# Unused matrix products at the start of a fused attention and feed-forward kernel

## The chip, the cores and the metric

The kernel runs on one core of one Trainium2 chip. The metric is the device time of one execution in microseconds (us). Three runs of the kernel before took 323.07, 323.85 and 324.44 us; their median, 323.85 us, is what the changed kernel is compared with.

## The reference

The block is a pre-norm transformer layer on `x` of shape (4, 512, 128) in float32: attention with 16 heads of 8 and ALiBi slopes, and then a feed-forward part in which all 8 experts (hidden width 256) are summed and scaled by a gate.

```python
x = x + attn(layernorm(x), w_attn, b_attn, w_proj, b_proj)
x = x + ffn(layernorm(x), gate_w, gate_b, rms_w, w1, b1, w2, b2)

# attn, 16 heads of 8
q, k, v = split(x @ w_attn + b_attn)
scores = q @ k.T / sqrt(8) + slopes * key_position
attn = softmax(where(causal, scores, -inf))
y = (attn @ v) @ w_proj + b_proj

# ffn
logits = x @ gate_w.T + gate_b
logits = logits * rsqrt(mean(logits ** 2) + eps) * rms_w
g = top_1(softmax(logits / 0.5))
h = gelu(einsum("nd,edh->neh", x, w1) + b1)
out = (einsum("neh,ehd->ned", h, w2) + b2).sum(experts) * g / (g + 1e-6)
```

## The kernel before

**Tiling.** The four batches `b` are worked on one after the other, each as one tile of 512 tokens. The 16 heads of a batch are four sets `s` of four heads (`q`, the quads). Queries and keys of a set are stacked into operands of 128 rows (`q_stack`, `k_stack`): three high and low parts of each number, the ALiBi term, and the negative row maximum, so that one product gives the finished score less its maximum. Products are of the type fp32r, and numbers are split into a high and a low part to keep the accuracy (`split_product`, L683: three products in place of one).

**What a set needs.** First the row maxima: `max_unit` on TensorE (L718, product at L732) writes scores into one of three banks `v_ring`, and VectorE's `max_unit` (L1058, L1066) reduces them. `transpose_max` (L741) turns the maxima round, VectorE splits them into `m_hi` and `m_lo`, and SyncE copies these into `q_stack` by DMA (`load_max`, L386 to L390). Then `exp_unit` on TensorE (L744, products at L754 and L760) writes into one of three banks `a_ring`, ScalarE takes exponentials of them (L559), and `pv` (L779) multiplies them by the values. The maxima of the next set, the projections, the feed-forward products (L685 to L687 from `ffn1`, L847 from `ffn2`) and transposes are put between these at places that the tables `EARLY_PLAN`, `LATER_PLAN` and `STAGES` give. Every engine runs its program strictly in the order written; semaphores tie the engines together.

**The start, which the change touches.** This is a chain from engine to engine. SyncE loads x (L353), constants and weights. VectorE takes the statistics of x (`take_x`, L970), the inverse root (`root_x`), and normalises (`normalise_x`, L979). TensorE transposes the result (`transpose_x`, L690, L696), and VectorE splits the transpose into `xT_hi` and `xT_lo` (`take_xT`, L962, L963). TensorE projects the keys, the queries and the values (`project_qk(0, 1)`, `project_qk(0, 0)`, `project_v(0)`). VectorE adds the bias (`take_k`, L1038, and `take_q`), ScalarE makes the high parts (`split_high`, L600), GpSimd and VectorE the low parts. SyncE, ScalarE and GpSimd then send keys and queries into the stacks by DMA (`send_k`, L326, and `load_q`, L370). When `q_lo` has landed, TensorE starts on the maxima of set 0.

**SyncE's queue after that.** `load_k(0, 0, [3])` and `load_k(0, 1)` send ten pieces of `k_hi` (L326). The last eight wait for `k_constants(1)` on ScalarE (L609), which ScalarE begins after it has made `q_hi` and issued four key transfers of its own. Behind them stand `w_proj`, `w2` (1 MB, L408), the residual x (L358), x of batch 1 (L353), and then `load_max(0, 0)`.

TensorE's program starts like this:

```python
transpose_x(0)
project_qk(0, 1)
project_qk(0, 0)
project_v(0)
for k in range(UNITS):
    max_unit(0, 0, k)
transpose_max(0, 0)
```

`unused` is a bfloat16 buffer of 128 x 3 x 512 into which VectorE's `max_unit` writes results that nobody reads. `ffn_bank` is the PSUM bank of `ffn2`; its first product of a batch starts a new sum (`start=(m == 0)`).

Of the kernel before, what the change touches and what calls it, by code (L numbers as in the profile page):

```python
# [35 lines left out]
P = 128  # L36
# [62 lines left out]
def block_kernel(nc, x, w_attn, w_proj, w1, w2, columns, rows, consts, out):  # L99
# [20 lines left out]
    with ExitStack() as ctx:  # L120
        def sb(name, shape, dt=F32):
            return ctx.enter_context(nc.sbuf_tensor(name, shape, dt))

        def bank(name):
            return ctx.enter_context(nc.psum_tensor(name, [P, 512], F32))

        def sem(name):
            return ctx.enter_context(nc.semaphore(name))
# [54 lines left out]
        unused = sb("unused", [P, V_BANKS, T], BF16)  # L183
# [36 lines left out]
        ffn_bank = bank("ffn_bank")  # L220
# [3 lines left out]
        cst_loaded = sem("cst_loaded")  # L224
        mask_loaded = sem("mask_loaded")
        ident_set = sem("ident_set")
        wa_loaded = sem("wa_loaded")
        rows_loaded = sem("rows_loaded")
        wp_loaded = sem("wp_loaded")
# [432 lines left out]
        def _(pe):  # L662
# [3 lines left out]
            def v_bank():  # L666

                n = uses[0]
                uses[0] += 1
                if n >= V_BANKS:  # L670
                    pe.wait_ge(v_freed, n - V_BANKS + 1)
                return v_ring[n % V_BANKS]
# [10 lines left out]
            def split_product(dst, lhs, rhs):  # L683

                pe.matmul(dst, lhs[0], rhs[0], start=True, stop=False)  # L685
                pe.matmul(dst, lhs[0], rhs[1], start=False, stop=False)  # L686
                return pe.matmul(dst, lhs[1], rhs[0], start=False, stop=True)  # L687


            def transpose_x(b):  # L690
                pe.wait_ge(xn_ready, b + 1)
                if b == 0:
                    pe.wait_ge(ident_set, 1)
                dst = v_bank()
                for n in range(TB):
                    last = pe.transpose(dst[:, n * P:(n + 1) * P], xn[:, n, :], ident)  # L696
                last.then_inc(v_filled, 1)

            def project_qk(b, part):
                pe.wait_ge(xT_ready, b + 1)  # L700
                if b == 0:
                    pe.wait_ge(wa_split, 2)
                cols = slice(part * C, (part + 1) * C)
                dst = v_bank()
                split_product(dst[:], (w_attn_hi[:, cols], w_attn_lo[:, cols]),
                              (xT_hi[:], xT_lo[:])).then_inc(v_filled, 1)

            def project_v(b):
                cols = slice(2 * C, 3 * C)
                dst = v_bank()  # L710
                for n in range(TB):
                    tok = slice(n * P, (n + 1) * P)
                    last = split_product(dst[:, tok], (xT_hi[:, tok], xT_lo[:, tok]),
                                         (w_attn_hi[:, cols], w_attn_lo[:, cols]))
                last.then_inc(v_filled, 1)


            def max_unit(b, s, k):  # L718
                if k == 0 and b < 2 and s == 0:
                    pe.wait_ge(q_const, SETS * (b + 1))  # L720
                if k == 0 and b == 0 and s % 2 == 0:
                    pe.wait_ge(k_const, QUADS * (s // 2 + 1))
                if k == 0:
                    pe.wait_ge(q_loaded, q_count(b + 1))
                q, kind = k // KINDS, k % KINDS
                if kind == 0 and s % 2 == 0:
                    pe.wait_ge(k_loaded[s // 2][q], K_LOADS * (b + 1))
                    pe.wait_ge(k_low_loaded[s // 2][q], K_LOW_LOADS * (b + 1))
                dst = v_bank()
                at = 0  # L730
                for n in MAX_BLOCKS[kind]:
                    last = pe.matmul(dst[:, at:at + P * (n + 1)], q_stack[b % 2][:, s, n * P:(n + 1) * P],  # L732
                                     k_stack[:, s, q, 0:P * (n + 1)], start=True, stop=True)
                    at += P * (n + 1)
                last.then_inc(v_filled, 1)
# [104 lines left out]
            def ffn2(b, m):  # L840
                n = NT * b + m
                pe.wait_ge(g_freed, n + 1)
                if b == 0 and m == 0:
                    pe.wait_ge(w2_loaded, 16)
                if b >= 1 and m == 0:
                    pe.wait_ge(ffn_evacuated, b)
                pe.matmul(ffn_bank[:], w2_sb[:, m, :], hidden[:, n % HB, :], start=(m == 0),  # L847
                          stop=(m == NT - 1)).then_inc(ffn2_done, 1)
# [8 lines left out]
            def side(b, s, k):  # L857

                for stage, of in due(STAGES, b, s, k, B):
                    if stage == "y_low":  # L860
                        transpose_y(of, 0)
                    if stage == "y_high":
                        transpose_y(of, 1)
                    if stage == "y_norm":
                        transpose_y_norm(of)
                    if stage == "attention":
                        project_y(of)
                    if stage == "z":
                        transpose_z(of)
                    if stage == "logits":  # L870
                        logits(of)
                    if stage == "ffn":
                        transpose_ffn(of)
                    if stage == "x":
                        transpose_x(of)
                    if stage == "q":
                        project_qk(of, 0)
                    if stage == "k":
                        project_qk(of, 1)
                    if stage == "v":  # L880
                        project_v(of)
# [4 lines left out]
                for m, at in zip(tiles, FFN2_AT):  # L886
                    if k == at:
                        ffn2(fb, m)

            transpose_x(0)  # L890
            project_qk(0, 1)
            project_qk(0, 0)
            project_v(0)
            for k in range(UNITS):
                max_unit(0, 0, k)
            transpose_max(0, 0)
# [48 lines left out]
        def _(dve):  # L945
# [21 lines left out]
            def statistics(src, stats, mv, ready):  # L967

                for n in range(TB):
                    ins = dve.bn_stats(stats[:, n, :], src[:, n, :])  # L970
                settle(ins)
                for n in range(TB):
                    ins = dve.bn_aggr(mv[:, n, :], stats[:, n, :])
                ins.then_inc(ready, 1)
# [8 lines left out]
            def take_x(b):  # L983
                dve.wait_ge(x_loaded, 16 * (b + 1))
                if b >= 1:
                    dve.wait_ge(xn_ready, b)
                statistics(x_in, stats1, mv1, x_stats_ready)

            def root_x():

                dve.wait_ge(x_stats_ready, 1)
                inverse_sqrt(dve, settle, rstd1[:], mv1[:, :, 1], 1.0, EPS_LN, rt[:, 0, :], rt[:, 1, :], fused=True)
                dve.sem_inc(x_rstd_ready, 1)
# [48 lines left out]
            def take_v(b):  # L1042
                bank_ = v_bank()
                if b < 2:
                    dve.wait_ge(v_const, 2 * (b + 1))
                else:
                    dve.wait_ge(pv_done, SETS * (b - 1))
                for s in range(SETS):
                    at = 8 * (s % 2)
                    src = bank_[:].rearrange("p (n q s i) -> p n q s i", n=TB, q=QUADS, s=SETS)[:, :, :, s, :]  # L1050
                    bias = bv_rows.rearrange("p (a q s i) -> p a q s i", a=1, q=QUADS, s=SETS)[:, :, :, s, :]
                    ins = dve.tensor_tensor(v_ones[b % 2][:, :, s, :, at:at + D], src,
                                            bias.to_broadcast([P, TB, QUADS, D]), ALU.add)
                settle(ins)
                dve.sem_inc(v_freed, 1)
                dve.sem_inc(v_ready, 1)
# [105 lines left out]
            def side(b, s, k):  # L1162

                for stage, of in due(STAGES, b, s, k, B):
# [32 lines left out]
                    if stage == "v":  # L1197
                        take_v(of)

            take_x(0)  # L1200
            root_x()
            normalise_x(0)
# [97 lines left out]
```

## Time and profile before

| | |
|---|---|
| runs | 323.07, 323.85, 324.44 us |
| the profiled execution, its own time | 324.16 us |
| its span in the profile | 322.4 us |
| TensorE busy, products (PE) | 291.8 us, 91% of the span |
| TensorE busy, weight loads (PEld) | 191.4 us, 59% |
| VectorE busy (DVE) | 190.1 us, 59% |
| ScalarE busy (ACT) | 193.9 us, 60% |
| GpSimd busy (POOL) | 76.1 us, 24% |
| chain that ended last, by engine | PE 81%, DVE 10%, DMA 3%, issue 2% |
| mean DMA traffic | 41 GB/s |

The span is the part of the profiled execution between its first and last recorded event; 1.76 us of the execution's own time lie outside it. Starts in the rows are counted from the start of the span. The duration of a product in a row takes in its way through the array, so that products that follow each other closely overlap; how fast TensorE streams is read from the distance between two starts. The chain is followed back from the last instruction, at each step to what released it.

### The profile page before, as it was taken

What the parts mean: (1) busy time and instruction counts of PE and PEld (TensorE: products, weight loads), DVE (VectorE), ACT (ScalarE), POOL (GpSimd) and SP (SyncE); (2) the same over time, 40 slices, a digit from 0 to 9 for tenths busy, and PEclk for the clock granted to TensorE, in tenths of its full rate; (3) what the DMA queues carried; (4) which work ended last, traced back from release to release, by engine and by line L of the source; (5) the groups of instructions that cost most, each with busy time, mean ns of one, the idle gap of its engine ahead of it and who ended that gap; (6) DMA issues with size and microseconds to landing.
All of it is one profiled execution on the core that took longest, in us unless ns stands there. A gap on an engine that the chain in (4) does not pass through costs nothing.

```text
span 322.4 us, 5513 instructions
## 1 busy us (share of the span) xinstructions
PE 291.8 (91%) x1784; PEld 191.4 (59%) x1784; DVE 190.1 (59%) x788; ACT 193.9 (60%) x323; POOL 76.1 (24%) x211
## 2 busy tenths in 40 slices
PE   0638799999969999999999999999999999999993
PEld 0435465666646666667666676657667655655651
DVE  4528479778777768564777785647776711451011
ACT  6462245556447468758577397767587786525362
POOL 3349312520133055002321181020300500000120
PEclk9999999999999999999999999999999999999999
DMA  6254300130300013003000140011001000000001
GB/s 181 91 146 121 134 4 0 33 123 2 92 29 0 0 39 123 3 0 100 19 3 2 35 142 19 2 34 49 3 3 37 0 4 0 0 2 4 30 0 33
DMA packets 12524, 13.23 MB, mean 41 GB/s; under 512 B 2064, under 2 KB 9104, under 8 KB 12240
## 3 DMA queue, kind: packets, MB, share of 16 engines
q1 hardware_dynamic: 11376, 11.70, 12.0%
q0 software_dynamic: 1024, 1.05, 1.6%
q8 instruction: 14, 0.23, 0.3%
q10 hardware_dynamic: 96, 0.13, 0.2%
q14 instruction: 14, 0.11, 0.1%
HBM read 5.14 MB, written 1.05 MB: 19 GB/s over the span
## 4 chain that ended last, share of the span: by engine, by line
PE 81%; DVE 10%; DMA 3%; issue 2%; ACT 1%; SPq 1%; DVEq 0%; ACTq 0%
PE ffn_bank L847 17%; PE a_ring L754 12%; PE v_ring L732 12%; PE pv_bank L779 11%; PE a_ring L685 5%; PE a_ring L760 5%; PE a_ring L687 4%; PE a_ring L686 4%; DVE unused L1066 4%; PE v_ring L808 1%; DMA q_stack<-q_lo 1%; PE v_ring L685 1%; PE v_ring L741 1%; DMA q_stack<-m_lo 1%; PE v_ring L686 1%
## 5 line engine op out<-in xcount | busy, mean ns | idle before, releaser
L1066 DVE CUSTOM_DVE_ANT_0 unused<-v_ring,cst 128x512 bf16<-128x512 f32 (+3 forms) x256 | 112.1, 487 | 52.1 <-PE v_ring L732 48.0
L559 ACT ACTIVATE probs<-a_ring 128x512 f32<-128x512 f32 (+1 forms) x192 | 92.4, 526 | 67.6 <-PE a_ring L760 66.6
L732 PE MATMUL v_ring<-k_stack,q_stack 128*128 128x512 f32 (+3 forms) x256 | 88.5, 417 | 7.3 <-DMA q_stack<-q_lo 5.1
L754 PE MATMUL a_ring<-q_stack,k_stack 128*128 128x512 f32 (+3 forms) x256 | 76.6, 359 | 2.0 <-DMA q_stack<-m_lo 2.0
L847 PE MATMUL ffn_bank<-hidden,w_sb 128*128 128x512 f32 x128 | 66.3, 602 | 1.1 <-ACT ffn_T L585 0.8
L732 PEld LDWEIGHTS v_ring<-k_stack,q_stack 128*128 128x128 f32 x256 | 48.6, 206 | 27.5 <-issue 17.1
L576 ACT ACTIVATE hidden<-a_ring,cols_sb 128x512 f32<-128x512 f32 x64 | 43.4, 688 | 32.5 <-PE a_ring L687 32.0
L754 PEld LDWEIGHTS a_ring<-q_stack,k_stack 128*128 128x128 f32 x256 | 46.5, 196 | 9.5 <-issue 5.6
L760 PE MATMUL a_ring<-score_mask,ident_bf 128*128 128x128 bf16 (+1 forms) x192 | 47.9, 251 | 0.0
L779 PE MATMUL pv_bank<-probs,v_ones 128*32 128x256 f32 (+3 forms) x512 | 42.3, 440 | 0.0
L685 PE MATMUL a_ring<-zT_hi,w_hi 128*128 128x512 f32 x64 | 33.0, 516 | 0.8 <-DVEq L965 0.8
L326 POOL DMA_DIRECT2D k_stack<-k_lo x32 | 18.1, 568 | 56.3 <-PE a_ring L760 51.6
L760 PEld LDWEIGHTS a_ring<-score_mask,ident_bf 128*128 128x128 bf16 x192 | 18.7, 97 | 20.5 <-issue 13.1
L687 PE MATMUL a_ring<-zT_hi,w_lo 128*128 128x512 f32 x64 | 25.2, 393 | 0.0
L686 PE MATMUL a_ring<-zT_lo,w_hi 128*128 128x512 f32 x64 | 25.1, 393 | 0.0
L847 PEld LDWEIGHTS ffn_bank<-hidden,w_sb 128*128 128x128 f32 x128 | 21.5, 192 | 5.9 <-ACT hidden L576 3.1
L1066 DVE DVE_READ_ACCUMULATOR2_ANT row_max<- 128x1 f32 x256 | 21.3, 83 | 0.0
L685 PEld LDWEIGHTS a_ring<-zT_hi,w_hi 128*128 128x128 f32 x64 | 12.1, 188 | 11.3 <-issue 7.1
L779 PEld LDWEIGHTS pv_bank<-probs,v_ones 128*32 128x32 f32 x512 | 12.3, 109 | 9.8 <-issue 6.5
L332 POOL TENSOR_SCALAR var<-mean_square 128x4 f32<-128x4 f32 x4 | 0.8, 188 | 69.5 <-DVE mean_square L1132 69.4
L576 ACT ACT_TABLE_LOAD x13 | 16.7, 1283 | 0.2
L686 PEld LDWEIGHTS a_ring<-zT_lo,w_hi 128*128 128x128 f32 x64 | 12.1, 189 | 4.8 <-issue 3.6
(110 smaller groups left out, 289.5 us busy)
## 6 DMA issues: line engine op xcount, KB each, us to landing
q_stack<-q_hi SPq DMA_DIRECT2D x8, 256.0 KB
k_stack<-k_hi SPq DMA_DIRECT2D x60, 32.0 KB
x_in<-x SPq DMA_DIRECT2D x4, 256.0 KB, 4.0
hidden<-w SPq DMA_DIRECT2D x1, 1024.0 KB, 8.3
k_stack<-k_lo POOLq DMA_DIRECT2D x32, 32.0 KB, 2.3
q_stack<-q_lo SPq DMA_DIRECT2D x4, 256.0 KB
w_sb<-w SPq DMA_DIRECT2D x1, 1024.0 KB, 5.1
x_res<-x SPq DMA_DIRECT2D x4, 256.0 KB, 3.6
```

The costliest lines, as they stand in the source:

```text
L326: queue.dma_start(k_stack[ROW_Q * q + g::ROW_D, 2 * half:2 * half + 2, q, :].bitcast(F32), part[rows:rows + QR // 2, :].bitcast(F32)).then ...
L559: act.activation(probs[:, n % 2, q, KIND_AT[kind]:KIND_AT[kind] + cols], a_bank()[:, 0:cols], ACT.Exp).then_inc(e_freed, 1)
L576: act.activation(hidden[:, n % HB, :], a_bank()[:], ACT.Gelu, bias=b1_cols[:, m:m + 1]).then_inc(g_freed, 1)
L685: pe.matmul(dst, lhs[0], rhs[0], start=True, stop=False)
L686: pe.matmul(dst, lhs[0], rhs[1], start=False, stop=False)
L687: return pe.matmul(dst, lhs[1], rhs[0], start=False, stop=True)
L732: last = pe.matmul(dst[:, at:at + P * (n + 1)], q_stack[b % 2][:, s, n * P:(n + 1) * P], k_stack[:, s, q, 0:P * (n + 1)], start=True, stop ...
L754: pe.matmul(dst[:, at:at + P * (TB - j)], k_stack[:, s, q, j * P:(j + 1) * P], q_stack[b % 2][:, s, j * P:T], start=(at == 0), stop=False, ...
L760: pe.matmul(diagonal, ident_bf[:], score_mask[:].unsqueeze(1).to_broadcast([P, blocks, P]), start=False, stop=True, skip_group_check=True) ...
L779: last = pe.matmul(pv_bank[QR * q:QR * (q + 1), j * P:T], v_ones[b % 2][:, j, s, q, :], probs[:, n % 2, q, at:at + cols], start=(s % 2 == ...
L847: pe.matmul(ffn_bank[:], w2_sb[:, m, :], hidden[:, n % HB, :], start=(m == 0), stop=(m == NT - 1)).then_inc(ffn2_done, 1)
L1066: ins = dve.tensor_tensor_reduce(unused[:, (uses[0] - 1) % V_BANKS, at:at + cols], bank_[:, at:at + cols], cst[:, C_MASK + T - cols:C_MASK ...
```

## The change

VectorE fills the first 512 columns of `unused` with ones before anything else and raises a new semaphore, `warm_set`. TensorE waits for it and then runs products of these ones with themselves (stationary 128 x 128, moving 128 x 512, bfloat16) into `ffn_bank`: 18 ahead of `transpose_x(0)`, 3 between the transposes and the first projection, and 12 between the last projection and the first maxima. Nothing reads what they write. No other instruction is moved, removed or altered.

```diff
+        warm_set = sem("warm_set")
...
+            def idle_products(count):
+
+                for _ in range(count):
+                    pe.matmul(ffn_bank[:], unused[:, 0, 0:P], unused[:, 0, :], start=True, stop=True)
+
...
+            pe.wait_ge(warm_set, 1)
+            idle_products(18)
             transpose_x(0)
+            idle_products(3)
             project_qk(0, 1)
             project_qk(0, 0)
             project_v(0)
+            idle_products(12)
             for k in range(UNITS):
                 max_unit(0, 0, k)
...
+            dve.memset(unused[:, 0, :], 1.0).then_inc(warm_set, 1)
             take_x(0)
             root_x()
             normalise_x(0)
```

## Rows read from the trace of the kernel before

**Rows 1.** Windows view: start and end, length, busy time (instructions) by engine, clock, DMA.

```profile
12.30:17.70 5.40, 5.38 (x18) 4.64 (x18) 2.19 (x3) 1.26 (x2) 1.42 (x2) 1.00 0.04 9
24.60:30.50 5.90, 5.04 (x12) 3.31 (x12) 5.90 (x30) 1.52 (x3) 5.80 (x7) 1.00 0.47 95
42.00:314.00 272.00, 266.49 (x1709) 174.34 (x1708) 166.82 (x694) 172.45 (x295) 55.74 (x182) 1.00 0.10 28
```

**Rows 2.** Chain that ended last, 8 to 37 us: start, length, what.

```profile
14.00 0.76 DVE k_full L1038
...
18.47 4.17 DMA q_stack<-q_lo
...
22.84 0.78 PE v_ring L732
...
32.53 3.50 DMA q_stack<-m_lo
```

**Rows 3.** Timeline of TensorE at the start: start, length, line, product, idle before.

```profile
9.53 1.11 PE L696 MATMUL v_ring<-cst,xn 128*128 128x128 f32 x4 [9.53 <-DVE xn L979]
12.31 0.80 PE L685 MATMUL v_ring<-xT_hi,w_attn_hi 128*128 128x512 f32 x1 [1.66 <-DVEq L965]
12.90 0.63 PE L686 MATMUL v_ring<-xT_lo,w_attn_hi 128*128 128x512 f32 x1
13.33 0.63 PE L687 MATMUL v_ring<-xT_hi,w_attn_lo 128*128 128x512 f32 x1
```

**Rows 4.** Timeline of TensorE, the same work for batch 1.

```profile
52.73 0.63 PE L696 MATMUL v_ring<-cst,xn 128*128 128x128 f32 x4 [0.65 <-DVE row_max L1066]
...
55.45 0.50 PE L685 MATMUL v_ring<-xT_hi,w_attn_hi 128*128 128x512 f32 x1
55.80 0.39 PE L686 MATMUL v_ring<-xT_lo,w_attn_hi 128*128 128x512 f32 x1
56.03 0.40 PE L687 MATMUL v_ring<-xT_hi,w_attn_lo 128*128 128x512 f32 x1
```

**Rows 5.** Timeline of TensorE, exponent units 0 and 6, set 0, then set 1.

```profile
36.16 0.77 PE L754 MATMUL a_ring<-q_stack,k_stack 128*128 128x512 f32 x1 [2.02 <-DMA q_stack<-m_lo]
...
41.77 0.40 PE L754 MATMUL a_ring<-q_stack,k_stack 128*128 128x384 f32 x2
...
48.36 0.44 PE L754 MATMUL a_ring<-q_stack,k_stack 128*128 128x512 f32 x1
...
51.55 0.40 PE L754 MATMUL a_ring<-q_stack,k_stack 128*128 128x384 f32 x2
```

**Rows 6.** Timeline of ScalarE and SyncE, 16 to 30 us.

```profile
16.22 0.63 ACT L600 ACTIVATE q_hi<-q_full 128x512 fp32r<-128x512 f32 x1 [0.65 <-DVEq L1025]
...
19.21 9.51 SPq L326 DMA_DIRECT2D k_stack<-k_hi  x10
29.25 0.43 SPq L408 DMA_DIRECT2D w_sb<-w  x1
```

**Rows 7.** Windows view, the stretch with the load of `w2`.

```profile
32.00:34.00 2.00, 1.65 (x4) 0.81 (x4) 2.00 (x9) 0.00 (x0) 2.00 (x1) 1.00 0.95 371
```

**Rows 8.** Timeline, the last work of TensorE.

```profile
317.73 0.66 PE L854 MATMUL v_ring<-cst,ffn_T 128*128 128x128 f32 x4 [0.78 <-ACT ffn_T L585]
```

**Rows 9.** Windows view, the end of the span.

```profile
320.50:321.00 0.50, 0.00 (x0) 0.00 (x0) 0.00 (x0) 0.00 (x0) 0.00 (x0) 1.00 0.57 173
321.00:321.50 0.50, 0.00 (x0) 0.00 (x0) 0.00 (x0) 0.00 (x0) 0.00 (x0) 0.74 1.12 338
```

**Rows 10.** Timeline of GpSimd and VectorE at the very start.

```profile
0.73 0.53 POOL L492 MEMSET zeros<- 128x512 f32 x1 [0.29 <-POOLq L1293]
...
3.79 0.87 DVE L970 BATCH_NORM_STATS2 stats<-x_in 128x6 f32<-128x128 f32 x4 [3.79 <-DMA x_in<-x]
```

**Rows 11.** Groups by line and form, 36.1 to 41.7 us, weight loads.

```profile
L760 PEld LDWEIGHTS a_ring<-score_mask,ident_bf 128*128 128x128 bf16 x6 | 0.8, 138 | 1.6 <-issue 1.4
```

## The prediction

> **What bounds the kernel now.** I read the windows first, then the chain, then TensorE's timeline. From 42 to 314 us TensorE is busy 266.5 of 272.0 us while VectorE and ScalarE have 100 us to spare [rows 1], so the bulk is TensorE's. What comes ahead of it is a chain in which TensorE mostly waits: for the normalised x until 9.53, for the split of its transpose until 12.31 [rows 3], for the DMA of `q_lo` until 22.84 [rows 2] and for that of `m_lo` until 36.16 [rows 5]. Since TensorE is never short of work after that, a microsecond won ahead of it should come off the end.
>
> The second thing to see is TensorE's speed. Full-width products (512 columns) start 0.43 us apart at 12.90 and 13.33 [rows 3], which is 1.2 columns per ns, the lower of the clock's two levels (1.2 GHz). The same products of batch 1 start 0.23 us apart at 55.80 and 56.03 [rows 4], the upper level, 2.4 GHz. The column of the granted clock prints 1.00 for both stretches, so at the start it is the distance of starts that tells the level. From the first exponent unit to the seventh TensorE needs 41.77 - 36.16 = 5.61 us in set 0 and 51.55 - 48.36 = 3.19 us in set 1, which has the same order of work there [rows 5]. So the clock rises only near 41 us, after five microseconds of unbroken work, and everything up to there is done at half rate.
>
> **The change, part by part.**
>
> *The fill.* VectorE has nothing to do until x lands at 3.79 [rows 10]. GpSimd filled 128x512 in 0.53 us from 0.73 on; VectorE's fill of the same shape in a type half as wide lies between nothing and that. It costs nothing, being covered by the load of x, and releases TensorE at about 1.3 us.
>
> *The 18 products.* At the lower level 18 x 0.43 = 7.7 us, from 1.3 to 9.0, and less if the clock rises on the way. TensorE is wanted at 9.53. Margin 0.5 us: nothing on the path. I expect the clock to be up by then, as unbroken full-width work brought it up within 5.2 us from 36.16 on.
>
> *The transposes and the 3 products.* With the clock up, the four transposes go from 1.11 us [rows 3] to 0.63 us [rows 4]: -0.48. The 3 products last 0.7 us at the upper level, 1.3 at the lower, and fit into the wait of 1.66 us for the split [rows 3]: nothing. If that cover were gone each would cost its 0.23 to 0.43 us.
>
> *The key projection.* From its first product to VectorE's reading of it: 14.00 - 12.31 = 1.69 us [rows 2, 3]. In batch 1 the three products begin at 55.45 and end at 56.43 [rows 4], and with the same hand-over of 0.04 us that is 1.02: -0.67. Sum so far 1.15 us. The value projection is off the path: it ends by 17.70 [rows 1] while the transfers run to 22.64 [rows 2].
>
> *The query projection.* It follows the key's, and gains about as much again, 3 x (0.43 - 0.23) = 0.6 us, less some 0.1 for VectorE being busy with the keys. The path to `q_lo` does not get this: SyncE issues its key pieces ahead of the queries, and these come after `k_full` at a fixed distance. But ScalarE makes `q_hi` at 16.22 and only then goes on to its key transfers and constants, for which SyncE's ten pieces at 19.21 wait, and behind those stands `w2` at 29.25 [rows 6]. So that queue moves up by 1.15 + 0.5 = about 1.65 us.
>
> *The 12 products.* From the end of the value projection, about 15.0 in the new times: 13.5 for the end of the queries, then twelve short products. Those take now what is left of the 18 products' stretch after six full ones, 17.7 - 15.0 = 2.7 us [rows 1, 3], and about half of it, 1.3 to 1.5, at the upper level. At the upper level 12 x 0.23 = 2.8 us: until 17.8. At the lower level 5.2 us: until 20.2. `q_lo` now lands at 22.64 - 1.15 = 21.5. Covered either way: nothing.
>
> *The maxima.* VectorE bounds them: busy 5.90 of 5.90 us [rows 1]. A faster TensorE would win only at the first unit, 0.3 us: 0.78 us [rows 2] against 0.44 for a full-width product at the upper level [rows 5], and that only if the clock is still up.
>
> *`m_lo`.* It is issued at 32.53 and takes 3.50 us [rows 2], against a DMA that is full, share 0.95, with `w2`, the residual and x [rows 7]. So its landing follows partly its own issue (up by 1.15) and partly the load ahead of it (up by 1.65). Bounds 1.15 and 1.65; I take 1.5, nearer to the second because of the full DMA.
>
> *The exponent units of set 0.* If the clock is up when they start, 5.61 - 3.19 = 2.4 us more. If not, nothing, as they then start at the lower level as now.
>
> **Is the clock still up at 34.6?** This decides. At the end of the span the clock falls again: TensorE's last work ends at 318.39 [rows 8]; the granted clock is 1.00 from 320.5 to 321.0 and 0.74 in the next half microsecond [rows 9], which is a fall to half about 2.85 us after that work. In the changed kernel TensorE is without work from 17.8 to 21.5, 3.7 us, longer than that. Then come the maxima, in which TensorE waits on VectorE: 12 products in 5.9 us [rows 1], three units of 1280 columns, which are 1.6 us of streaming at the upper level. And then the wait of 2 us for `m_lo` [rows 5]. I take it that the clock falls in the wait for `q_lo` and does not come back in the maxima, as it does not now, though TensorE is busy 5.04 of 5.90 us there [rows 1].
>
> The Trainium skill, "TensorE: Matmul & The Clock Gate", section on HAM oscillation, says that waits for DMA between bursts of products let the clock fall, so that the next burst starts slowly. By that rule the 2.4 us stay lost; the fall at the end of this trace agrees with it.
>
> The same page, Part 4 on transposes, says that the full clock does not engage for transposes. By that rule the sum would lack its 0.48 us. The trace speaks against it: 0.63 against 1.11 us for the same four transposes [rows 3, 4].
>
> **The sum.** 0.48 + 0.67 = 1.15 us at `q_lo`, 1.5 us at the first exponent unit, and no more: 324.16 - 1.5 = 322.66 for an execution like the profiled one, which lies 0.31 above the median; on the median 323.85 - 1.5 = 322.35 us. About 0.5% (1.6 us) is what a measurement of this kernel can tell from no change, so this lies at that bound.
>
> **The rivals.**
>
> *The clock stays up all the way.* For it: the fall at the end came after more than a mere pause in one place; the gaps now are each broken by some work, and the longest is only 0.9 us longer than the 2.85 us. Against it: that one gap, and the thin work behind it. Gain 1.65 + 2.4 = 4.0 us: 319.8 us. 36%.
>
> *The change doesn't do what it says.* TensorE was busy 5.38 of 5.40 us from 12.30 to 17.70 and the clock did not rise [rows 1, 3], so work alone is no guarantee. Against it: the second half of that stretch were short products, and this is unbroken full-width work. 323.85 us, no change. 11%.
>
> *The products outlast their gap (slower).* The 18 must take under (9.53 - 1.3) / 18 = 0.457 us each. If each also paid for its own weight load, 0.138 us for this type and size [rows 11], that would be 0.57 us: 18 last until 11.6, 2.1 us too late for the transposes, and the 12 last 6.8 us from 19.8 to 26.6, past the landing of `q_lo` at 24.7 by 1.9. Together 4.0 us: 327.9 us. Against it: at 12.90 and 13.33 every product has a weight load of its own and they still start 0.43 us apart [rows 3]. 5%.
>
> **How the numbers follow.** Clock up in the projections, down again by the exponents: 48%, 322.35 us, with 322.2 to 322.7 by the bounds at `m_lo`. Up all the way 36%, 319.8. No effect 11%, 323.85. Slower 5%, 327.9. A range from 319.4 to 323.6 takes in the first two with the scatter of the runs (0.4 us) and a part of the third. Faster by over 0.5% (under 322.2): the 36% and a third of the 48%, 52%. Within 0.5%: 43%. Slower: 5%.
>
> **What would show it.** In the changed profile the starts of the 18 products should go from 0.43 to 0.22 us apart before 9 us, the transposes take 0.63 us, and the key projection hand over after 1.0 us. `q_lo` should be waited for until 21.7 in place of 22.84, and the first exponent unit start near 34.7. Then the seventh should start 5.6 us later (my forecast) or 3.2 us later (the first rival). The forecast is wrong if the maxima, or the products of the first exponents, start 0.22 us apart, if TensorE's transposes wait on the 18 products, or if the 1.5 us won at 34.7 are not found again at 60 us.

## The result and the profile after

The changed kernel takes 322.94 us (median of 20 runs, 321.75 to 324.33), beside 324.0 us for the kernel before (20 runs, 323.07 to 324.62). The ratio is 0.9972, with an interval from 0.996 to 0.9983: 0.28% faster, a real gain, though within the half per cent that counts as no change here. The forecast was 322.35 us, with a range from 319.4 to 323.6.

The head of the page of the profiled execution (323.62 us, span 321.8): busy time by engine, then the granted clock in 40 slices.

```profile
PE 299.8 (93%) x1816; PEld 193.3 (60%) x1817; DVE 190.8 (59%) x789; ACT 194.0 (60%) x323; POOL 75.8 (24%) x211
...
PEclk9985599999999999999999999999999999999999
```

TensorE is 8 us busier and the kernel still a little shorter. The clock column, which stood at 9 throughout, now shows a fall. It records a level of one half only after it has recorded a fall; the lower level in which the kernel starts is not in it, before or after.

TensorE's timeline: start, length, line, product, idle before.

```profile
1.46 6.97 PE L694 MATMUL ffn_bank<-unused 128*128 128x512 bf16 x18 [1.46 <-DVE unused L1210]
9.44 0.66 PE L702 MATMUL v_ring<-cst,xn 128*128 128x128 f32 x4 [1.01 <-DVE xn L989]
9.93 0.81 PE L694 MATMUL ffn_bank<-unused 128*128 128x512 bf16 x3
11.75 0.50 PE L686 MATMUL v_ring<-xT_hi,w_attn_hi 128*128 128x512 f32 x1 [1.02 <-DVEq L975]
...
14.54 2.76 PE L694 MATMUL ffn_bank<-unused 128*128 128x512 bf16 x11
21.61 1.51 PE L738 MATMUL v_ring<-k_stack,q_stack 128*128 128x512 f32 x4 [4.31 <-DMA q_stack<-q_lo]
...
34.93 0.77 PE L760 MATMUL a_ring<-q_stack,k_stack 128*128 128x512 f32 x1 [2.01 <-DMA q_stack<-m_lo]
...
40.88 0.63 PE L760 MATMUL a_ring<-q_stack,k_stack 128*128 128x384 f32 x2
...
47.76 0.45 PE L760 MATMUL a_ring<-q_stack,k_stack 128*128 128x512 f32 x1
```

The 18 products end at 8.43, a microsecond ahead of the transposes at 9.44. (One of the 12 has no record.) The transposes take 0.66 us in place of 1.11 [rows 3]. The rows that answer to [rows 2], the chain:

```profile
12.76 0.76 DVE k_full L1048
...
17.24 4.18 DMA q_stack<-q_lo
21.61 0.78 PE v_ring L738
...
31.30 3.49 DMA q_stack<-m_lo
```

From the first key product to VectorE it is 12.76 - 11.75 = 1.01 us, where it was 1.69. `q_lo` is issued 1.23 us earlier, takes as long, and the first exponent unit starts 1.23 us earlier, 34.93 in place of 36.16. By the seventh unit the lead is 41.77 - 40.88 = 0.89 us, and at the first unit of set 1 it is 48.36 - 47.76 = 0.60 us [rows 5]. The spans differ by 0.6 us as well. So half of what was won at the start is given back between 35 and 42 us. In the medians of many executions the gain is 1.06 us, so the 0.6 us belongs to this pair of profiled executions and not to every one. The windows tell why it is less than 1.23 here: length, busy time by engine, granted clock, DMA.

```profile
20.00:21.00 1.00, 0.00 (x0) 0.00 (x0) 0.00 (x0) 1.00 (x2) 0.00 (x0) 1.00 0.70 228
21.00:22.00 1.00, 0.39 (x1) 0.41 (x2) 0.00 (x0) 1.00 (x2) 0.00 (x0) 0.52 0.27 76
41.00:42.00 1.00, 1.00 (x8) 0.91 (x7) 0.73 (x3) 0.55 (x2) 0.00 (x0) 0.74 0.00 0
```

The clock falls at 21.04 (1.00 to 0.5 with a mean of 0.52 in that microsecond), in the wait for `q_lo`, and rises at 41.52. It rose near 41.3 in the trace of before too, where the products between 40.9 and 41.5 change their pace. The work came 1.23 us earlier and the rise did not, so the exponents ran 6.6 us at the lower level in place of 5.1.

### The profile page after: what moved, and what is told of

Same layout as the page of the kernel before. It is cut to its first block, busy times and chain, and to the rows that moved or that the text cites. A ratio compares the mean times of both kernels' runs of the same rounds, so it can differ in the third digit from the quotient of the medians.

```text
span 321.8 us, 5579 instructions
## 1 busy us (share of the span) xinstructions
PE 299.8 (93%) x1816; PEld 193.3 (60%) x1817; DVE 190.8 (59%) x789; ACT 194.0 (60%) x323; POOL 75.8 (24%) x211
## 4 chain that ended last, share of the span: by engine, by line
PE 79%; DVE 12%; DMA 3%; issue 2%; ACT 1%; SPq 1%; DVEq 0%; ACTq 0%
PE ffn_bank L853 17%; PE a_ring L760 12%; PE v_ring L738 11%; PE pv_bank L785 11%; PE a_ring L686 5%; PE a_ring L766 5%; DVE unused L1076 5%; PE a_ring L688 4%; PE a_ring L687 4%; DMA q_stack<-q_lo 1%; PE v_ring L814 1%; DMA q_stack<-m_lo 1%; PE v_ring L747 1%; PE v_ring L798 1%; DMA x_in<-x 1%
```

## The experiments

Times are medians in us and ratios to the kernel before on the same chip. "Rise" and "fall" of the clock are worked out from the granted clock of one-microsecond windows of each profiled execution; "first exponent" is the start of the first exponent unit there. A profiled execution is one of its kernel's: those of e2, e4 and e6 are the fastest or near it, those of e5 and e9 the slowest, so the last three columns don't rank the kernels.

| kernel | time | ratio (interval) | first exponent | clock in the profiled execution | span |
|---|---|---|---|---|---|
| full change | 322.94 | 0.9972 (0.996 to 0.9983) | 34.93 | fall 21.04, rise 41.52 | 321.8 |
| e1 fill only | 324.12 | 1.0012 (0.9998 to 1.0026) | 36.02 | none recorded | 322.3 |
| e2 only the 18 | 323.51 | 0.9987 (0.9969 to 1.0004) | 34.65 | fall 17.58, rise 38.06 | 320.1 |
| e3 28 for the 12 | 322.74 | 0.9966 (0.9953 to 0.9979) | 34.99 | fall 24.06, rise 41.12 | 321.7 |
| e4 bridge | 322.41 | 0.9959 (0.9932 to 0.9985) | 34.84 | up throughout | 318.7 |
| e5 thicker bridge | 321.11 | 0.9913 (0.9891 to 0.9935) | 35.84 | fall 37.38, rise 40.80 | 321.3 |
| e6 full change + 4 at `m_lo` | 321.75 | 0.9922 (0.9905 to 0.9938) | 34.43 | fall 20.78, rise 34.42 | 318.6 |
| e7 32 for the 18 | 323.94 | 0.9998 (0.9983 to 1.0012) | 36.73 | fall 24.44, rise 41.52 | 322.8 |
| e8 9 for the 18 | 323.88 | 0.9999 (0.9989 to 1.0009) | 35.92 | fall 7.52, rise 14.36, fall 21.18, rise 41.66 | 322.5 |
| e9 only the 4 at `m_lo` | 322.37 | 0.9959 (0.9937 to 0.9981) | 36.26 | none recorded | 322.8 |
| e10 the 18 and the 4 | 321.91 | 0.9948 (0.9925 to 0.9971) | 35.09 | fall 12.2, rise 15.6, fall 19.02, rise 36.08 | 319.5 |
| e11 full change again | 323.14 | 0.9978 (0.9962 to 0.9993) | 35.10 | fall 11.98, rise 15.4, fall 22.22, rise 39.3 | 321.0 |
| e12 only the 18 again | 323.34 | 0.9978 (0.9966 to 0.9991) | 34.91 | fall 16.82, rise 40.72 | 321.5 |

**e1: is it TensorE's work at all?**

```diff
-            idle_products(18)
...
-            idle_products(3)
...
-            idle_products(12)
```

> All 33 products are left out; VectorE's fill and TensorE's wait for it stay. My theory (all of the gain is TensorE's clock): nothing, ratio 1.000 (0.999 to 1.001), key projection again 1.69 us from its first product to VectorE. A rival (the fill or the extra wait moves the start itself, for instance by keeping VectorE awake) would show part of the 1.1 us of the full change here: ratio near 0.997 to 0.998.

1.0012, with 1 just inside the interval, and the products of the projection back at 0.43 us from start to start:

```profile
12.15 0.79 PE L686 MATMUL v_ring<-xT_hi,w_attn_hi 128*128 128x512 f32 x1 [1.67 <-DVEq L972]
12.74 0.63 PE L687 MATMUL v_ring<-xT_lo,w_attn_hi 128*128 128x512 f32 x1
13.17 0.63 PE L688 MATMUL v_ring<-xT_hi,w_attn_lo 128*128 128x512 f32 x1
```

The fill and the wait bring nothing; the products are the cause.

**e2 and e12, e11: what are the 3 and the 12 worth?**

```diff
             idle_products(18)
             transpose_x(0)
-            idle_products(3)
...
-            idle_products(12)
```

> The 3 and the 12 products are left out, the 18 stay. My theory: the 12 cover a wait that ends too late for them anyway, and the clock falls by the maxima with or without them, so the ratio is that of the full change, 0.997 (0.996 to 0.998): projections at 0.23 us from start to start, maxima and first exponents at 0.43. Rival (the 3 hold the clock up over the split of x): the projections fall back to 0.43 us and about 0.7 of the 1.15 us at the first key transfers is lost: ratio near 0.999.

0.9987 against 0.9972. By the number this is nearer to the rival's 0.999 than to my range, but the intervals overlap, and in the profiled execution the projections kept the upper pace without the 3: 1.01 us from the first key product (11.55) to VectorE (12.56). So both were run again side by side:

> The full change once more, beside e12 on the same chip. Ratio 0.9965 to 0.998; against e12 it tells what the 3 and the 12 are worth.

> e2 once more, beside e11. If the 3 and the 12 are worth nothing, the two ratios agree within 0.001. If they matter, this one is again 0.001 to 0.002 nearer to 1 than e11.

0.9978 both. So nothing is seen of the 3 and the 12, though with intervals of about 0.0015 to either side a gain of up to some 0.6 us could not be told from none. What they change is when the clock falls: at 17.58 and 16.82 without them, at 21.04 and 22.22 with them, and both times there is nothing on the path between. The 3 do not secure the projections either. In e11's profiled execution the clock fell in the middle of the first key projection, with the 3 products just done:

```profile
9.00:11.00 2.00, 1.30 (x7) 0.68 (x7) 1.22 (x4) 2.00 (x5) 1.64 (x1) 1.00 0.23 98
11.00:12.00 1.00, 0.33 (x1) 0.30 (x2) 0.47 (x1) 0.58 (x1) 0.73 (x3) 0.99 0.00 0
12.00:15.00 3.00, 3.00 (x11) 2.51 (x9) 1.35 (x2) 0.63 (x1) 0.23 (x1) 0.50 0.00 0
15.00:16.00 1.00, 1.00 (x9) 1.00 (x8) 0.15 (x1) 0.63 (x1) 1.00 (x1) 0.80 0.00 0
```

**e3: which stretch drops the clock, the wait for `q_lo` or the maxima?**

```diff
-            idle_products(12)
+            idle_products(28)
```

> 28 products in place of the 12, so that TensorE is busy until about 20.6 us in place of 17.3, and waits under 1.5 us for q_lo. Two theories of the fall. If it is the wait for q_lo that drops the clock, it now stays up through the maxima (their products 0.22 us apart) and, if the thin work of the maxima can hold it, the first exponent units take 3.2 us: gain about 4 us, ratio 0.988. If the thin work of the maxima drops it by itself, the clock falls some microseconds later, the exponents start low, and the ratio is that of the full change with up to 0.3 us more, 0.996 to 0.997. I lean to the second (60%).

0.9966, and the clock outlives the wait, to fall in the maxima:

```profile
20.00:24.00 4.00, 2.44 (x12) 1.28 (x10) 1.82 (x9) 4.00 (x6) 1.41 (x3) 1.00 0.32 89
24.00:25.00 1.00, 0.83 (x4) 0.49 (x2) 1.00 (x5) 0.74 (x2) 1.00 (x3) 0.53 0.49 72
25.00:30.00 5.00, 4.05 (x12) 2.83 (x11) 4.43 (x23) 0.00 (x0) 4.86 (x5) 0.50 0.39 96
```

So in this execution the clock fell in the thin work of the maxima, at VectorE's pace, with no wait longer than 0.83 us between 20.7 and 24 us. Filling the wait for `q_lo` did not carry the clock to the exponents in any of the 12 executions: their mean granted clocks are 0.970 to 0.977, where e4's execution with the clock up throughout has 0.997.

**e4 and e5: bridge the maxima as well.**

```diff
+        ones = sb("ones", [P, T], BF16)
...
-            idle_products(12)
+            idle_products(28)
             for k in range(UNITS):
                 max_unit(0, 0, k)
+                idle_products(1)
             transpose_max(0, 0)
             for k in range(PLACES):
                 for unit in maxima_due(-1, k):
                     if unit[1] == 1:
                         max_unit(*unit)
+                        idle_products(1)
+            idle_products(7)
```

> As e3, with one more product of ones behind each of the 17 max units ahead of the first exponents and 7 in the wait for m_lo; the ones have a buffer of their own, so that VectorE may write its unused results meanwhile. TensorE then never waits long from 1.5 us on. My theory: the clock stays up to the exponents, which start near 34.7 us and need 3.2 us for the first six intervals in place of 5.6: ratio 0.987 to 0.989 (320 us). Rival: the clock falls all the same (ones don't hold it, or the pauses are still too long); then each max unit and its product take longer at the lower level than VectorE's reduction, and the maxima become 2 to 4 us longer: ratio 1.003 to 1.010.

The expectation miscounts the places: the extra product stood behind 14 max units, and the 7 ahead of the last three units, so that the wait for `m_lo` was still empty. The profiled execution did what the theory says:

```profile
34.84 0.47 PE L761 MATMUL a_ring<-q_stack,k_stack 128*128 128x512 f32 x1 [1.99 <-DMA q_stack<-m_lo]
...
38.05 0.40 PE L761 MATMUL a_ring<-q_stack,k_stack 128*128 128x384 f32 x2
```

Six intervals in 3.21 us, span 318.7: this is the first rival of the prediction, at 3.7 us under the span of before. But only 4 of 12 executions took 320.5 to 320.7 us. Three took 322.1 to 322.6 and five 323.5 to 324.2, these five with a mean granted clock of 0.983 to 0.989, so with a fall in them. Both theories came true, each in a part of the runs.

e5 filled what e4 had left, 32 for the 28, 3 more ahead of `transpose_max`, one behind each of the 17 units, 2 for the 7, and at the first exponent:

```diff
                 if n == 0 and k == 0:
+                    idle_products(8)
                     pe.wait_ge(mask_ready, 2)
```

> Thicker than e4: 32 products before the first keys, one behind each of the 17 max units ahead of the first exponents (e4 had it behind 14), 3 more before the transpose of the maxima, 2 before the third of the last five units, and 8 in the wait for m_lo itself, which e4 left empty (its 7 stood three units ahead of it, and 1.99 us of waiting were left). My theory: in the runs of e4 near 324 us the clock fell in that empty stretch or in the maxima; filled, more runs stay up all the way: median 320.6 to 321.5 us, ratio 0.989 to 0.993, and the profiled execution has its first six exponent intervals in 3.2 us. Rival: the phase decides as before, and where the clock falls the extra products cost more (e4's slow runs again, or slower, up to 327 us): ratio 0.995 to 1.003.

0.9913, 321.11 us, the lowest median of the study, though its interval overlaps that of e6 below. Of six executions five took 320.6 to 321.5. Its profiled execution is the sixth, 323.08 us. Even so the clock fell there, in the midst of the exponents, soon after a wait of 1.77 us:

```profile
34.00:36.00 2.00, 0.23 (x2) 0.19 (x1) 0.00 (x0) 0.00 (x0) 0.00 (x0) 1.00 0.59 175
36.00:37.00 1.00, 1.00 (x7) 0.55 (x7) 0.06 (x1) 0.59 (x2) 0.00 (x0) 1.00 0.00 0
37.00:38.00 1.00, 1.00 (x6) 0.58 (x6) 0.84 (x3) 0.99 (x3) 0.00 (x0) 0.69 0.00 0
```

The fall is not all that made it slow. Its exponents start at 35.84, 1.0 us later than those of e4, as SyncE spent 1.82 us on issuing `w2` in place of 0.43 and `m_lo` landed at 35.70.

**e6, e9 and e10: get the rise earlier, where it pays.** If the given-back half comes from the rise not moving, work just ahead of the exponents should move it.

```diff
                 if n == 0 and k == 0:
+                    idle_products(4)
                     pe.wait_ge(mask_ready, 2)
```

> The full change plus 4 products in the wait for m_lo, directly ahead of the first exponents (4 x 0.43 = 1.7 us in a wait of 2.0). My theory: the part of the 1.2 us that is given back comes from a rise of the clock that does not move with the work; unbroken work that starts 1.7 us earlier lets the clock rise earlier in a part of the runs, never later: 0 to 1 us more than the full change, ratio 0.994 to 0.997. Rival: the products in the wait push the exponents back or change nothing in the clock: ratio 0.997 to 0.999.

0.9922, beyond the 0.994 that I had put as the best case. In the profiled execution the four products fill the wait and the clock rises as the exponents start:

```profile
32.45 1.93 PE L695 MATMUL ffn_bank<-ones 128*128 128x512 bf16 x4
34.43 0.47 PE L762 MATMUL a_ring<-q_stack,k_stack 128*128 128x512 f32 x1
...
37.65 0.40 PE L762 MATMUL a_ring<-q_stack,k_stack 128*128 128x384 f32 x2
```

From 34.43 to 37.65 it is 3.22 us where the full change had 5.95. This is the better of two kinds: two of the six executions took 320.5 to 320.7 us, with a mean granted clock of 0.977 and 0.978, and four 321.7 to 322.0, with 0.969 and 0.970.

> Only 4 products, in the wait for m_lo; none at the start. My theory: two separate gains. The projections go at 0.43 us as before (nothing of the 1.15 us), and the exponents start at 36.1 as before, but the clock rises earlier in a part of the runs: 0.5 to 1.3 us, ratio 0.996 to 0.9985. Rival: the 4 products pay only because the start had been won before (the rise keeps its time, and only work that comes earlier meets it): ratio 0.999 to 1.000.

Alone, the four give 0.9959, just past the better end of what I expected. The two gains add up within the intervals (0.9959 x 0.9972 = 0.993, beside 0.9922), so they look separate. In its executions there are two kinds again, five from 321.9 to 322.4 us and three from 323.8 to 324.6; the profiled one is of the second, with products at the lower pace until about 42 us, and its first exponent starts at 36.26 after a last wait of 0.27 us. That the clock rose earlier in the other five is therefore not shown by a trace.

> 18 products at the start and 4 in the wait for m_lo; the 3 and the 12 are left out. If the 3 and the 12 do nothing on the path, this equals e6: ratio 0.992 (0.990 to 0.9945). If they matter (they hold the clock up over the split of x in runs in which it otherwise falls), it is slower than e6 by 0.5 to 1 us: ratio 0.994 to 0.996.

0.9948, inside the range that I had given for "they matter" and just outside the other. The interval (0.9925 to 0.9971) reaches into both and overlaps that of e6, so e10 does not decide whether the 3 and the 12 help beside the four.

**e7 and e8: the number of the first products.**

```diff
-            idle_products(18)
+            idle_products(32)
```

> 32 products in place of the 18 ahead of the transposes. With the clock rising between 5 and 8 us they last until 9.8 to 11.3 us, past 9.4, when the normalised x is there. My theory: the overrun lies on the path one for one, as nothing hides it: the transposes start at 10 to 11.3 in place of 9.44, and the time is 0.5 to 1.8 us more than with the full change: ratio 0.999 to 1.003. Rival: slack behind the transposes (the wait for the transfers) absorbs it: ratio 0.997 still.

```profile
1.46 9.99 PE L694 MATMUL ffn_bank<-unused 128*128 128x512 bf16 x32 [1.46 <-DVE unused L1210]
11.28 0.60 PE L702 MATMUL v_ring<-cst,xn 128*128 128x128 f32 x4
11.72 0.81 PE L694 MATMUL ffn_bank<-unused 128*128 128x512 bf16 x3
13.55 0.50 PE L686 MATMUL v_ring<-xT_hi,w_attn_hi 128*128 128x512 f32 x1 [1.02 <-DVEq L975]
```

The transposes start 1.84 us later than with 18, the projections 1.80 and the exponents 1.80: nothing absorbs the overrun until there. The ratio is 0.9998, 0.8 us behind the full change by the ratios; again about half of the shift is gone at the end.

> 9 products in place of the 18: until about 5.3 us, followed by 4 us without work. My theory: they are too few in most runs to have the clock up when x comes, the transposes and projections go at 0.43 us as before, and the 12 at the end last until 22.8 at that rate, just under the landing of q_lo: ratio 0.999 to 1.001. Rival (any work ahead helps in proportion): half the gain, 0.9985.

0.9999. In the profiled execution the clock fell at 7.52, 2.6 us after the last of the nine, and the transposes took 1.12 us. The exponents start at 35.92, 0.24 us ahead of before. The rival, help in proportion, falls.

**What a microsecond at the lower level costs.** From the first exponent to the end of the span, beside the time from the first exponent to the rise:

| kernel | first exponent to rise | first exponent to end of span |
|---|---|---|
| e6 | 0.0 | 284.17 |
| e10 | 1.0 | 284.41 |
| e2 | 3.4 | 285.45 |
| e11 | 4.2 | 285.90 |
| e12 | 5.8 | 286.59 |
| e3 | 6.1 | 286.71 |
| full change | 6.6 | 286.87 |

That is 2.70 us over 6.6, or 0.41 us for each microsecond at the lower level. Three traces that the table leaves out fit it to 0.1 us: before (5.1 and 286.24), e7 (4.8 and 286.07) and e8 (5.7 and 286.58). Shifting the exponents ahead by 1.23 us under a rise that came 0.2 us later costs (1.23 + 0.2) x 0.41 = 0.6 us, which is what the two profiled executions show as given back.

## Why the prediction was right, and where a step missed

- **The fill and the 18 products.** Off the path, as forecast: from 1.46 to 8.43, with 1.0 us to spare (forecast 1.3 to 9.0, with 0.5); e1 shows that the fill costs nothing, e7 that the margin is real and what lies past it.
- **The transposes.** 0.45 us (1.11 to 0.66), forecast 0.48. The Trainium skill, "TensorE: Matmul & The Clock Gate", Part 4, says that the full clock does not engage for transposes. For the pace of these four the traces disagree: 0.66 us here and 0.63 us in batch 1 before, against 1.11 us at the lower level. Whether transposes help to bring the clock up, no run here tests.
- **The key projection.** 0.68 us, forecast 0.67. Together with x, which was normalised 0.09 us earlier, this makes the 1.23 us at `q_lo`, forecast 1.15. In e11 the clock fell in the first key projection and the hand-over took 1.44 us (11.68 to 13.12), so the term is not had whole in every execution.
- **The 3 and the 12.** Costed at nothing, and e11 beside e12 shows nothing, within some 0.6 us.
- **The maxima and the fall.** The clock fell in the wait for `q_lo`, as forecast. The Trainium skill, "TensorE: Matmul & The Clock Gate", section on HAM oscillation, says that waits for DMA between bursts of products let the clock fall; this fall, 3.7 us after the last product ahead of it, agrees. e3, where the clock fell in the maxima with that wait filled, adds that the maxima can drop it as well; the prediction had both as reasons and could not tell them apart.
- **The query projection, and with it `m_lo`: first mis-sized term.** I gave the queries 0.5 us on top of the keys, so that the queue with `w2` should move up by 1.65 us, and took 1.5 us for `m_lo`. The queries gained 15.28 - 13.83 = 1.45 us, only 0.2 more than the keys, as VectorE was still busy with the keys when their products were ready (before, then after):

```profile
15.28 0.75 DVE L1023 TENSOR_SCALAR q_full<-v_ring,cols_sb 128x512 f32<-128x512 f32 x1 [0.53 <-PE v_ring L687]
...
13.83 0.75 DVE L1033 TENSOR_SCALAR q_full<-v_ring,cols_sb 128x512 f32<-128x512 f32 x1 [0.32 <-DVE k_full L1048]
```

`w2` moved up by 29.25 - 28.06 = 1.19 us:

```profile
17.95 9.59 SPq L327 DMA_DIRECT2D k_stack<-k_hi  x10
...
28.06 0.43 SPq L409 DMA_DIRECT2D w_sb<-w  x1
```

The landing of `m_lo` moved with it, by 1.24 us. As its own issue moved by 1.23 us too, this pair can't tell which of the two it followed. The other traces can:

| kernel | issue of `w2` | issue of `m_lo` | landing of `m_lo` | landing after issue of `w2` |
|---|---|---|---|---|
| before | 29.25 | 32.53 | 36.03 | 6.78 |
| full change | 28.06 | 31.30 | 34.79 | 6.73 |
| e1 | 29.10 | 32.93 | 35.88 | 6.78 |
| e3 | 27.98 | 30.92 | 34.86 | 6.88 |
| e12 | 27.99 | 31.51 | 34.78 | 6.79 |

`w_sb` in the rows is `w2`. In all traces but e5's, where the issue of `w2` alone took 1.4 us longer, and e6's, whose chain does not show the landing, `m_lo` lands 6.6 to 6.9 us after the issue of `w2`, while its own transfer takes from 2.95 to 3.95 us. In e1 `m_lo` was issued 0.40 us later than before and still landed 0.15 us earlier, as `w2` was:

```profile
29.10 0.43 SPq L409 DMA_DIRECT2D w_sb<-w  x1
...
32.93 2.95 DMA q_stack<-m_lo
```

So the landing goes with the load ahead of `m_lo` in SyncE's queue, as the prediction half supposed, and the wrong term was how far that load moves. Faster maxima alone bring nothing then: in e3 `m_lo` was issued 0.38 us earlier than with the full change and landed 0.07 us later.

- **The exponents, second mis-sized term.** "If not, nothing, as they then start at the lower level as now." They start at the lower level, but they also stay there longer, as the rise came at 41.52 where it had come near 41.3. In the profiled pair this is the larger miss, 0.6 of the 1.23 us; in the medians, where the gain is 1.06 us, only some 0.2 us is missing from the 1.23, and the term above, 0.3 us, is as large. In the pair it is why a microsecond won ahead of TensorE's bulk did not come off the end whole, which the first paragraph of the prediction had taken for granted. The prediction's own sign of being wrong, that what was won is not found again at 60 us, came true (before, then after; 0.62 us):

```profile
59.43 0.40 PE L732 MATMUL v_ring<-k_stack,q_stack 128*128 128x512 f32 x1
...
58.81 0.40 PE L738 MATMUL v_ring<-k_stack,q_stack 128*128 128x512 f32 x1
```

- **The rivals.** Up all the way at 319.8 us did not happen with this change in 32 executions: none has a mean granted clock above 0.971. e4 and e6 show that its price was nearly right, spans of 318.7 and 318.6 beside 322.4. The slower rival fails by its premise, the rate of the products, and e7 shows its mechanism at work.

What stays open is what sets the moment of the rise. In the executions profiled here it came between 3.4 and 6.6 us after the first exponent where nothing was put ahead of it, and changes that moved the work by more than a microsecond left it within 0.4 us of 41.3 in five traces (before, full change, e3, e7, e8) while it came 2 to 3.3 us earlier in e2 and e11. Whether a change moves it cannot be read from one trace of each.

## What to carry to other kernels

Products that nobody needs are worth their place where TensorE's next work at the lower clock is on the path, and a wait right ahead of it is as good a place as the start of the kernel: four in the 2 us wait before the first long stretch brought 0.9959 alone, and 33 at the start 0.9972. The intervals overlap, so the four are at least not behind. When a step ahead of a clock rise is won, count the stretch up to the rise again, since it may grow by what was won; here each microsecond of it cost 0.41. The version to keep is e6, or e5: they were faster than both kernels, 0.9922 and 0.9913, with intervals clear of the change's own, but six executions each and not told apart from one another.

## What was not expected of the hardware

The kernel before is itself of several kinds. Of 35 executions that ran beside e1 to e4, 16 had a mean granted clock of 0.998 or 0.999, so no fall but the one at the end, and took 323.66 to 324.42 us. Another 15 had 0.965 or 0.966, which is about 22 us at one half after a recorded fall; as the rise ahead of the bulk is near 41 us, the clock must have been up for a while before 20 us and have fallen again. They took 322.97 to 323.89 us. The last four had 0.962 and took 324.56 to 324.90 us. No trace of one of the second kind was taken, so it is only argued that part of what the 18 products buy is had by chance in many executions without them, and that this is one reason why the gain is 1 us in the median. The prediction read one trace, of the first kind, and took its pace for that of every execution. TensorE's pace at the start is not one number, and the difference between two single executions (up to 1.9 us within the same kernel) is larger than the effect of the change.
